# Order of work at the end of each token step: the second norm's rate, the scaled rows, and the contraction with A2

## The edit

On GpSimd the rate of chunk `e`'s second norm is issued before the weighing of tile 5's second expert, where it stood after it. On ScalarE the rows scaled by that rate come before the last silu and before the high parts of tile 5, where they stood after both, and that silu comes before those high parts. On VectorE the summary is added, then the last gate is taken, then tile 5's low parts, where the order was low parts, gate, summary. On TensorE the first three passes of the A2 contraction take tiles 0 to 4 of all three passes, then tile 5 of all three, then tile 6, where they took tiles 0 to 5 of all three and then tile 6.

```diff
@@ GpSimd
                     if g is not None and s == 4:
                         begin_rate(g)
+                    if e is not None and s == FT - 1:
+                        rstd(e, "mv2", "rstd2", 1, shift=True)
                     if c is not None:
                         weigh(c, 2 * s)
...
-                if e is not None:
-                    rstd(e, "mv2", "rstd2", 1, shift=True)
                 if c is not None:
                     weigh(c, 2 * FT - 1)
@@ ScalarE
-                if c is not None:
-                    high(c, FT - 2)
-                    silu(c, 2 * FT - 1)
                 if e is not None:
                     need(act, "xq", min(e + 1, CHUNKS - 1), 1)
                     normed(e, "rstd2", "xm")
                 if c is not None:
+                    silu(c, 2 * FT - 1)
+                    high(c, FT - 2)
                     high(c, FT - 1)
@@ VectorE
-                if c is not None:
-                    low(c, FT - 2)
-                    gate(c, 2 * FT - 1)
                 if e is not None:
                     plus_summary(e)
+                if c is not None:
+                    gate(c, 2 * FT - 1)
+                    low(c, FT - 2)
+                if e is not None:
                     stats(lambda j: y4[:, j, :], e, "mv3")
@@ TensorE
                     second(c, FT - 1)
-                    for q in range(3):
-                        back(c, q, range(FT - 1))
-                    for q in range(3):
-                        back(c, q, (FT - 1,))
+                    for fs in (range(FT - 2), (FT - 2,), (FT - 1,)):
+                        for q in range(3):
+                            back(c, q, fs)
                     back(c, 3, range(FT))
```

## The program it belongs to

```python
x = x + tanh(g_ffn[0]) * L0_ffn(layernorm(x))                 # first feed-forward block
y = layernorm(x) + summary                                    # L1_xattn on the second norm (mv2, rstd2)
x = x + (y - mean(y)) / sqrt(var(y) + 1e-5) * gamma + beta    # third norm (mv3, rstd3)
z = layernorm(x)                                              # fourth norm (mv4, rstd4)
# L1_ffn(z), a mixture of 8 experts of rank 32 on a shared base, top 2, F = 896
for k in range(2):
    x2 = silu(z @ W1.T + lora1_k) * (z @ W3.T + lora3_k)      # "gated", slot k
    out += rw[k] * (x2 @ W2.T + (x2 @ A2[e_k].T) @ B2[e_k])
x = x + tanh(g_ffn[1]) * out
```

## The kernel as it stood

| what | value |
|---|---|
| time, median of 3 runs | 1474.16 us |
| lowest, highest | 1466.49, 1479.13 us |
| the profiled execution: time, span | 1470.7, 1468.9 us |
| mean granted TensorE clock | 0.941 |
| busy over the span: PE, DVE, ACT, POOL | 83%, 66%, 50%, 44% |
| busy in 1070 to 1170 us: PE, DVE, ACT, POOL | 94.59, 70.10, 44.06, 41.91 us of 100 |

### One profiled run, no edit

The page is one execution under the profiler, slowest core; times in us unless marked ns, Lnnn a source line. Parts: engine busy times, 40 slices in busy tenths (PEclk is TensorE's granted clock), DMA queues, the critical chain, the costliest instruction groups (busy, mean ns, idle before and its releaser), DMA issues.

```text
span 1468.9 us, 24645 instructions
## 1 busy us (share of the span) xinstructions
PE 1225.1 (83%) x8932; PEld 585.1 (40%) x8932; DVE 974.6 (66%) x1802; ACT 740.5 (50%) x1262; POOL 651.0 (44%) x934
## 2 busy tenths in 40 slices
PE   2786778888893541998998998998998998999988
PEld 0232223322231321445445445545444544545435
DVE  6886767878852755477478487478477578558334
ACT  1585767878786051652562552563563563553221
POOL 6455555666523032264264264264264264254141
PEclk9998889999997755999999999999999999999999
DMA  7888988888733000000000000000000000000000
GB/s 190 212 218 225 225 222 206 214 206 202 189 86 121 15 15 0 1 15 1 15 15 1 15 15 1 16 15 1 15 16 0 15 16 1 15 15 1 15 0 15
DMA packets 106682, 102.15 MB, mean 70 GB/s; under 512 B 18369, under 2 KB 93634, under 8 KB 106306
## 3 DMA queue, kind: packets, MB, share of 16 engines
q1 hardware_dynamic: 105266, 94.02, 25.4%
q10 hardware_dynamic: 1296, 6.55, 1.5%
HBM read 60.70 MB, written 38.80 MB: 68 GB/s over the span
## 4 chain that ended last, share of the span: by engine, by line
issue 26%; POOL 23%; PE 8%; DVE 3%; ACT 1%; POOLq 0%; DVEq 0%
PE X L1325 6%; POOL weighted L863 6%; POOL mixed L869 5%; POOL weighted L858 5%; POOL hq L887 2%; POOL x L915 2%; POOL sm L847 1%; PE Y L1458 1%; DVE x L1208 1%; ACT d L998 1%; DVE st L1063 1%; DVE d L1202 1%; POOL sm L842 1%; PE Y L1450 1%; POOL sm L844 0%
## 5 line engine op out<-in xcount | busy, mean ns | idle before, releaser
L597 DVE TENSOR_REDUCE neg_max<-s 128x4 f32<-128x1024 f32 x256 | 297.8, 1209 | 23.8 <-PE s L634 23.0
L546 ACT ACTIVATE probs<-s 128x512 f32<-128x512 f32 x512 | 277.2, 604 | 53.6 <-PE s L629 49.5
L1325 PE MATMUL X<-a_masked,area 128*128 128x512 bf16 x1344 | 303.8, 379 | 0.0
L629 PE MATMUL s<-area 50*128 50x256 bf16 x1024 | 184.2, 287 | 72.4 <-DVE neg_max L597 57.5
L634 PE MATMUL s<-area 48*128 48x256 bf16 x1024 | 183.9, 299 | 35.5 <-DMA area<-parts_scratch 25.2
L1325 PEld LDWEIGHTS X<-a_masked,area 128*128 128x128 bf16 x1344 | 130.3, 98 | 152.0 <-DVE gated L1074 1.5
L1325 PE MATMUL X<-xT_hi,area 128*128 128x512 bf16 x576 | 173.4, 383 | 18.4 <-DVE gated L1074 18.4
L858 POOL TENSOR_TENSOR weighted<-gated,rw_rows 128x512 f32<-128x512 f32 x56 | 70.9, 1266 | 258.7 <-issue 150.7
L937 ACT ACTIVATE sil<-X 128x512 f32<-128x512 f32 x112 | 66.8, 596 | 226.8 <-PE X L1325 226.8
L658 PE MATMUL pv<-probs,area 128*32 128x256 f32 x2048 | 172.6, 411 | 0.3 <-ACT probs L546 0.3
L1074 DVE TENSOR_TENSOR gated<-sil,X 128x512 f32<-128x512 f32 x112 | 76.9, 687 | 134.6 <-ACT sil L937 133.5
(11 more groups left out here) (190 smaller groups left out, 2109.6 us busy)
## 6 DMA issues: line engine op xcount, KB each, us to landing
area<-parts_scratch SPq DMA_DIRECT2D x64, 384.0 KB, 6.0
parts_scratch<-parts SPq DMA_DIRECT2D x64, 192.0 KB, 4.4
parts_scratch<-parts SPq DMA_DIRECT2D x96, 128.0 KB, 4.5
pv_scratch<-pv_sb SPq DMA_DIRECT2D x64, 128.0 KB
area<-in_values_dram SPq DMA_DIRECT2D x32, 128.0 KB, 4.0
area<-pv_scratch SPq DMA_DIRECT2D x32, 128.0 KB
area<-inverse_scratch SPq DMA_DIRECT2D x32, 128.0 KB
h<-summaries SPq DMA_DIRECT2D x32, 128.0 KB
```

What stands on the lines that cost most here:

```text
L546: nc.scalar.activation(probs[:, i % PROBS, :, :].rearrange("p a q -> p (a q)"), s2[:, place_of_head[i] % 3, :], ACT.Exp, scale=SCALE).then ...
L597: nc.vector.tensor_reduce(neg_max[:, T % 2, :, h, :], s1[:, 2 * (n % 2):2 * (n % 2) + 2, :].rearrange("p b (m l) -> p b m l", m=2), AX.X, ...
L629: last = nc.tensor.matmul(s2[:, r % 3, k * D:(k + 1) * D], second[rows2, 1, k * P:(k + 1) * P], second[rows2, 0, :], start=True, stop=True)
L1325: last = mm(out, lhs[a], rhs[b], start=start and i == k == 0, stop=stop and 3 * i + k == n - 1, skip_group_check=True)
```

## On the chip

Run time stayed within half a per cent, down by 0.32%.

The kernel takes 1465.23 us (median of 20 runs, 1460.21 to 1472.56), against 1471.2 us for the kernel before over 20 runs beside it (1464.26 to 1479.13). The ratio is 0.9968 with a 95% interval of 0.9953 to 0.9984, so the change is worth 2.4 to 6.9 us, 4.7 us in the middle. (The two medians lie 5.97 us apart; the ratio is not their quotient.)

The account below looks back on a forecast made before the run. TensorE was taken to set the pace in the token stage, with step ends gaining only what the chain of norms gains. 0.7 us in each of seven steps and 1 us in the last made 6 us: 1468 us, within 1459 to 1477.

Parts of the forecast that it names:

- Its frame: TensorE, end of steps with norms: gain is whatever the chain of norms gains; only the last step keeps its 1 us.
- main term: End of each step with norms: the block's last addition starts sooner, worth 0.7 us per step over seven steps.
- The scaled rows near 1108.5: ScalarE, second norm: with the rate taken at once, scaled rows start near 1108.5 instead of 1113.00, some 4.5 us sooner.
- The last weighing near 1113, the addition of beta near 1115.5 to 1116, the third norm's rate done near 1120.5: GpSimd's queue: weighing comes no sooner, most of the head start is lost, third rate ends near 1120.5 against 1120.79.
- The addition that ends the block near 1120.8, bound by the third rate, since VectorE's product with gamma would end sooner: VectorE, block end: first product moves ahead of the third rate's end, so the addition starts near 1120.8 instead of 1121.53.
- TensorE's wait for tile 5's low part goes and that for the fourth norm's rows grows by as much: TensorE, end of steps with norms: the low-part wait, 6.6 us over seven, goes; TensorE arrives 1 us sooner at the other.
- 1 us in the last step: TensorE, last step, which has no norms: it keeps the 1 us from the wait that goes.
- The strongest way to the other side: Weighing slowed 0.3 us per operation, beta and third rate slip 1 us, transposition 1 us later in seven steps: about 1481 us.

## Afterwards

### Why the prediction was right, and where its terms were not

The prediction of 1468 us and a gain of 6 us holds: 1465.23 us and a ratio of 0.9968, or 4.7 us. Its frame held as well: a step with norms gets shorter only by what the chain of norms gains, and most of the head start on the scaled rows is lost again. That the sum came so near is in part luck: its main term, 0.7 us in each of seven steps, measured 0.20 to 0.25 in six of them, and 1.67 of the 4.0 us between the two traces are a fall of the clock that it did not have.

**The main cause.** In the step read, the scaled rows of the second norm start 4.45 us sooner, and the addition that ends the block starts 0.21 us sooner. The gain is small because this head start is lost in two places of VectorE's list. First, the last gate and tile 5's two low parts (the low halves of the bf16 split) now stand between the summary and the third norm's statistics, and one of them took 1.76 us instead of 0.68 beside GpSimd's weighing; so the statistics start 1.55 us sooner and not 4.45. Second, VectorE stands still while GpSimd adds beta: its first low part of tile 6 takes 2.22 us (0.86 before) and ends 0.55 us after GpSimd's 2.35 us addition, which takes the next 1.36 us. The second loss is shown by a run: with that addition done for one column of 256, and the other columns left without it, the low part took 0.69 us, the steps fell from 109.84 to 108.33 us and the time to 0.9912 of before, and still only 1.73 of the 4.45 us came through. With the last silu and the last gate put ahead of the scaled rows and the summary, GpSimd's addition ended 0.87 us sooner and the steps were 0.87 us shorter (1459.6 us). With the addition moved behind the third norm's rate, it met VectorE's product with gamma, which took 3.76 us instead of 1.66. The first loss is read from the rows; no run took tile 5's work out of that place alone.

**The scaled rows near 1108.5.** Right: 1108.55. (Times of the changed kernel are put on the time axis of before, 7.66 us later, by the second norm's statistics.)

**The last weighing near 1113, the addition of beta near 1115.5 to 1116, the third norm's rate done near 1120.5.** Right but for beta: 1112.91, 1116.20 and 1120.58. The weighing and the sum behind it took 0.38 and 0.33 us longer than before, beside VectorE's low parts.

**The addition that ends the block near 1120.8, bound by the third rate, since VectorE's product with gamma would end sooner.** This step failed. The addition started at 1121.32. The rate was done at 1120.58, but VectorE's product with gamma ended only at 1121.28, behind the low part that stood still. The term of 0.7 us per step was 0.20 to 0.25 in six steps and 0.47 in the first.

**TensorE's wait for tile 5's low part goes and that for the fourth norm's rows grows by as much.** The sum was right, the place was not. TensorE still waits 1.06 us for a low part, now tile 6's, and then the same 2.64 us for the fourth norm's rows. VectorE's low part of tile 6 stands directly ahead of the product with gamma, so both waits end with the same list. With the contraction reordered alone the waits moved in the same way, and the time stayed at 1.0005 of before.

**1 us in the last step.** It was 0.53 us from the last turning of the rows to the end; the wait that goes there was 0.36 us and not 1.15 as in six other steps. The reordered contraction alone gave 0.52 us there.

**What the sum lacked.** The granted clock fell from 2.4 to 1.2 GHz after the wait for the fourth norm in three steps of the trace before and in two after, at 1.67 us each, with the same 2.64 us idle ahead of it. That is 1.67 of the 4.0 us between the two traces; the chain of norms and the last step give the other 2.3. Why one step fewer fell stays open, and one trace of each kernel can't tell whether that belongs to the change; so 2.3 us is what the traces show for it, against 4.7 us in the times. With the contraction reordered alone, the same three steps fell as before.

**The strongest way to the other side** was that the weighing, slowed beside VectorE, would make the chain 1 us later. Its slowing was real (0.71 us for the two operations) and put the addition of beta 0.76 us later, but that addition then took 2.35 us instead of 3.33, since VectorE's summary no longer ran beside it, and ended 0.22 us sooner.

**Neither half works alone.** The order of the three engines without that of the contraction cost 1.0%: TensorE's first pass came to tile 5 some 4.8 us before its low part was there. The reordered contraction is what lets the other three put tile 5 off.

### What to carry to other kernels

When a chain passes back and forth between VectorE and GpSimd, lay the instructions of both engines on one time axis before pricing a new order, and look for VectorE operations that end a fixed time after a GpSimd one, whatever their own start: those are not slow, they stand still. A head start ahead of such a pair comes through only as far as the end of the GpSimd operation moves, and moving that operation can merely make another VectorE one stand still: with the addition of beta ahead of the weighing it started 5.2 us sooner and the steps were 0.1 us shorter. Price what is put into the list ahead of a chain, too: here three instructions took 2.9 of 4.45 us. And where two waits of one engine hang on the same list of another, removing the first hands its time to the second.

### What the runs showed of the hardware

VectorE's low part (two operands in SBUF) ended 0.54 to 0.56 us after one of GpSimd's large operations of two operands (the weighing, the sum behind it, the addition of beta) whenever it took over 0.8 us: 43 times before and 39 times after, between 700 and 1440 us. The Trainium skill, "SBUF — State Buffer", section "Who interferes with whom", says that a VectorE instruction with two SBUF inputs contends with a GpSimd instruction that reads SBUF; its section "Summary: rules for kernel authors" says that the one which comes second blocks until the first is done. For these operations the traces agree, in both directions: the addition of beta took 3.33 us before, where it began 0.33 us into VectorE's summary, and 2.35 us after, with no summary beside it. For GpSimd's power of 128x4 values (two operands as well) they show less. It took 1.34 us for the third rate, beside VectorE's low part and product, and 1.02 us for the fourth norm, with neither beside it; but a low part that began inside such a power and ended before it still took 0.68 us, as at 1099.56 in the changed kernel, where the power ran from 1098.97 to 1100.52.

What I had not expected is how the clock answers to a wait that stays the same: after 2.64 us idle it fell to half in some steps and not in others (three of seven before, two of seven after), while with the rate ahead of beta, after waits of 3.7 to 4.4 us, six of seven transpositions began at half the clock, and most steps were some 2 us longer than the wait alone explains.
